# Graph layer: adjacency loaded as bf16 and transposed by DMA, mask moved into the exponent, two sets of accumulators, reordered prelude

### Which function is being tuned?

```python
hn = relu(layernorm(x))                       # 2048 x 256
gate_a = sigmoid(concat([adj @ hn, hn]) @ Wa.T + ba)
gate_b = sigmoid(concat([adj @ hn, hn]) @ Wb.T + bb)
h = hn @ W_sa
scores = (h @ a_left)[:, None] + (h @ a_right)[None, :]
e = where(adj != 0, exp(-leaky_relu(scores, 0.01)), 0)
x_a = (e / (e.sum(1) + 1e-5)) @ h
x_b = adj @ (hn @ W_gcnb) + b_gcnb
out = x + sigmoid(gate_a * x_a + gate_b * x_b)
```

### Which lines change?

- adj is loaded by DMAs from GpSimd's queue that cast it to bf16, in pieces of 256 rows x 1024 columns, and turned by DMA transposes from SBUF to SBUF on SyncE's queue; TensorE transposes no adj. VectorE copies the turned tile into adjT (float32r) in place of ScalarE.
- The mask is an addition: VectorE adds (turned == 0) to the left score divided by 2^64; ScalarE's Prelu multiplies by 2^64 and adds the right score, and Exp of the negative gives e with zeros where adj is 0. The clear and the predicated copy are gone. The high part moves from ScalarE to VectorE; GpSimd still forms the low part.
- The accumulators alternate between two sets of four PSUM banks; the attention sums are read from PSUM without a copy, and y has two buffers.
- The head vectors come from TensorE (W_sa transposed, then 4 small matmuls) in place of the broadcast DMA and the reductions.
- The prelude's order changes, the loops are unrolled, and the sums of the last two tiles are ordered so that all adj sums end before the attention sums.

The diff, cut:

```diff
-        a_all = sb("a_all", [2 * D])
...
-        dot_junk = sb("dot_junk", [D])
...
-        adj_acc, att_acc = bank[0:RB], bank[RB:2 * RB]
...
+        adj_acc = [bank[4:6], bank[0:2]]
+        att_acc = [bank[6:8], bank[2:4]]
...
+            def turn_piece(k):
+                slot = k % CAST_RING
+                sp.wait_ge(cast_loaded[slot], 16 * (k // CAST_RING + 1))
+                if k >= TURN_RING:
+                    sp.wait_ge(arg_ready, TILES_A_PIECE * (k - TURN_RING + 1))
+                    sp.wait_ge(adjT_ready, TILES_A_PIECE * (k - TURN_RING + 1))
+                for r in BOTH:
+                    sp.dma_start_transpose(adj_turned[:, k % TURN_RING, :, r * P:(r + 1) * P],
+                                           adj_cast[:, slot, r, :]).then_inc(piece_turned[k % TURN_RING], 16)
...
-            sp.dma_start(a_all[:, :], a_sa.broadcast_to([P, 2 * D])).then_inc(a_loaded, 16)
...
+            def load_piece(k):
+                s, half = divmod(k, HALVES)
+                if k >= CAST_RING:
+                    pool.wait_ge(piece_turned[(k - CAST_RING) % TURN_RING], 16 * RB * ((k - CAST_RING) // TURN_RING + 1))
+                cols_ = slice(half * HALF_COLS, (half + 1) * HALF_COLS)
+                pool.dma_start(adj_cast[:, k % CAST_RING], adj_rows[s, :, :, cols_]).then_inc(cast_loaded[k % CAST_RING], 16)
...
+            def low_part(n):
+                pool.wait_ge(e_hi_ready, n + 1)
+                if n >= RING:
+                    pool.wait_ge(tile_summed, n - RING + 1)
+                nc.gpsimd.tensor_tensor(e_lo[:, n % RING], score[:, n % SCORE_RING], e_hi[:, n % RING].bitcast(f32),
                                         ALU.subtract).then_inc(e_lo_ready, 1)
...
+            for n in range(ALL):
+                s, t = divmod(n, TILES)
+                if n % TILES_A_PIECE == 1 and piece(n) + 3 < PIECES:
+                    load_piece(piece(n) + 3)
+                if n + SPLIT < ALL:
+                    low_part(n + SPLIT)
+                if s >= 1 and t == SQUASH:
+                    centre(s - 1)
+                if s >= 1 and t == FINISH:
+                    finish(s - 1)
             nc.gpsimd.tensor_scalar(x_sb[:, JB - RB:JB, :], x_sb[:, JB - RB:JB, :], 1.0, 0.5,
                                     ALU.mult, ALU.add).then_inc(shifted, 1)
...
+            def leak(n):
+                act.wait_ge(arg_ready, n + 1)
                 for b in range(TB):
...
+                    j = n % TILES * TB + b
+                    last = nc.scalar.activation(score[:, n % SCORE_RING, b, :], score[:, n % SCORE_RING, b, :], ACT.Prelu,
+                                                bias=own[:, j, RIGHT:RIGHT + 1], scale=LIFT, alpha=SLOPE)
+                last.then_inc(leak_ready, 1)
...
+            def exponential(n):
+                act.wait_ge(leak_ready, n + 1)
+                nc.scalar.activation(score[:, n % SCORE_RING], score[:, n % SCORE_RING], ACT.Exp,
+                                     scale=-1.0).then_inc(e_ready, 1)
...
-            def select(s, t):
-                n = s * TILES + t
-                count = apart(dve, n + 1)
-                dve.wait_ge(exp_ready, count)
-                dve.wait_ge(e_zeroed, count)
-                dve.wait_ge(adjT_ready, count)
-                nc.vector.copy_predicated(e[:, t % ERING], staged[t % RING].bitcast(u16),
-                                          score[:, t % RING]).then_inc(e_ready, 1)
-                following = ahead_of(s, t, 2)
...
+            def argument(n):
+                s, t = divmod(n, TILES)
+                wait_piece(dve, n)
+                if t == 0:
+                    dve.wait_ge(left_ready, s * ROWS // GW + 1)
+                if n >= SCORE_RING:
+                    dve.wait_ge(e_lo_ready, n - SCORE_RING + 1)
+                left = left_all[:, s * ROWS:(s + 1) * ROWS].unsqueeze(1).broadcast_to([P, TB, ROWS])
+                nc.vector.scalar_tensor_tensor(score[:, n % SCORE_RING], turned(n), 0.0, left, ALU.is_equal,
+                                               ALU.add).then_inc(arg_ready, 1)
+            def take_adj(n):
+                wait_piece(dve, n)
+                if n >= RING:
+                    dve.wait_ge(tile_summed, n - RING + 1)
+                nc.vector.tensor_copy(adjT[:, n % RING], turned(n)).then_inc(adjT_ready, 1)
+            def high_part(n):
+                dve.wait_ge(e_ready, n + 1)
+                if n >= RING:
+                    dve.wait_ge(tile_summed, n - RING + 1)
+                nc.vector.tensor_copy(e_hi[:, n % RING], score[:, n % SCORE_RING]).then_inc(e_hi_ready, 1)
...
+            for n in range(ALL):
+                s, t = divmod(n, TILES)
+                if n + ARGUE < ALL:
+                    argument(n + ARGUE)
+                if n + SPLIT < ALL:
+                    take_adj(n + SPLIT)
+                if s >= 1 and t == TAKE:
+                    take_sums(s - 1)
+                    gate_logit(s - 1)
+                if s >= 1 and t == WEIGH:
+                    denominators(s - 1)
+                if s >= 1 and t == BLEND:
+                    gates(s - 1)
+                    weigh(s - 1)
+                    gate_conv(s - 1)
+                    blend(s - 1)
+                if n + SPLIT < ALL:
+                    high_part(n + SPLIT)
+            for r in BOTH:
+                take_sums(LAST, [r])
+                gate_logit(LAST, [r])
+            for r in BOTH:
+                gates(LAST, [r])
+                gate_conv(LAST, [r])
+            for r in BOTH:
+                denominators(LAST, [r])
+                weigh(LAST, [r])
+                blend(LAST, [r])
             dve.wait_ge(shifted, 1)
...
+            def head_vectors():
+                pe.wait_ge(cols_ready, 1)
+                pe.wait_ge(w_saT_ready, 1)
+                heads = cols[:, ROW_A:ROW_A + 4].rearrange("p (h k) -> p k h", h=2)
+                for c in range(DC):
+                    for k in range(DC):
+                        last = nc.tensor.matmul(small_out[:, 16 + 2 * c:18 + 2 * c], w_saT[:, k, c * P:(c + 1) * P],
+                                                heads[:, k, :], start=k == 0, stop=k == DC - 1)
+                last.then_inc(v_done, 1)
...
-            def transpose_tile(s, t):
-                n = s * TILES + t
-                pe.wait_ge(adj_loaded[t // LOAD], 16 * (s + 1))
-                if not isinstance(n, int) or n >= RING:
-                    pe.wait_ge(e_ready, n - RING + 1)
+                last.then_inc(left_spread, 1)
+            def wait_accumulators(s, acc_kind, r):
+                if s == 0:
+                    pe.wait_ge(left_ready, GROUPS)
+                    pe.wait_ge(hnT_lo_ready, DC * GROUPS)
+                elif s == 1:
+                    pe.wait_ge(unit_hi_taken, UNITS)
+                    pe.wait_ge(unit_lo_taken, UNITS)
+                elif acc_kind == 0:
+                    pe.wait_ge(conv_ready, RB * (s - 2) + r + 1)
...
+            def sum_adj(n, r):
+                s, t = divmod(n, TILES)
+                pe.wait_ge(adjT_ready, n + 1)
+                if n == 0:
+                    pe.wait_ge(unit_lo_taken, UNITS)
+                    pe.wait_ge(unit_hi_taken, UNITS)
+                    pe.wait_ge(consts_ready, 1)
+                if t == 0:
+                    wait_accumulators(s, 0, r)
...
+            for n in range(ALL - 2):
+                for r in BOTH:
+                    sum_adj(n, r)
+                for r in BOTH:
+                    last = sum_att(n, r)
                 last.then_inc(tile_summed, 1)
...
+            for r in BOTH:
+                for n in range(ALL - 2, ALL):
+                    sum_adj(n, r)
+            for r in BOTH:
+                for n in range(ALL - 2, ALL):
+                    sum_att(n, r)
```

More of the change, by code:

```diff
@@ new lines, in graph_layer @@
+        with ExitStack() as late:
+            conv = sb("conv", [RB, SUM], f32, late)
+            conv_gated = sb("conv_gated", [RB, D], f32, late)
+            mixed = sb("mixed", [RB, D], f32, late)
+            sig = sb("sig", [RB, D], f32, late)
+            y = sb("y", [2, RB, D], f32, late)
+        bank = [ctx.enter_context(nc.psum_tensor(f"bank{i}", [P, 512], f32)) for i in range(8)]
+        adj_acc = [bank[4:6], bank[0:2]]
+        att_acc = [bank[6:8], bank[2:4]]
+        hnT_out = bank[4:6]
@@ L153, in graph_layer @@
+        piece_turned = [sem(f"piece_turned{k}") for k in range(TURN_RING)]
         ident_cleared = sem("ident_cleared")
         ident_ready = sem("ident_ready")
-        ident_b_ready = sem("ident_b_ready")
         consts_ready = sem("consts_ready")
-        dve_steps = sem("dve_steps")
+        rows_turned = sem("rows_turned")
+        cols_ready = sem("cols_ready")
+        w_sa_turned = sem("w_sa_turned")
+        w_saT_ready = sem("w_saT_ready")
+        v_done = sem("v_done")
+        w_cols_ready = sem("w_cols_ready")
@@ L160, in graph_layer @@
         std_ready = sem("std_ready")
```

(241 more changed lines are left out.)

778 lines of the change are left out of this document (271 added, 507 removed).

### What does the profiler show before the change?

How to read it: one execution, slowest core, us unless ns; L and a number is a source line. 1 busy time by engine, 2 the same in 40 slices (tenths; PEclk the granted TensorE clock), 3 DMA queues, 4 the chain that set the end, 5 groups by cost and what they waited for, 6 DMA issues and landing times.

```text
span 224.4 us, 5502 instructions
## 1 busy us (share of the span) xinstructions
PE 209.4 (93%) x1817; PEld 206.4 (92%) x1817; DVE 183.2 (82%) x404; ACT 157.1 (70%) x349; POOL 144.7 (64%) x176
## 2 busy tenths in 40 slices
PE   7268998999999999999999999999999999999990
PEld 6258998999999999999999999999999999999990
DVE  3178887878998998799789978997999799879425
ACT  2333679879978677878786977788778767787602
POOL 2343317219867669866975897589569956986650
PEclk9966999999999999999999999999999999999999
DMA  5596000233333322730463055207331631100011
GB/s 133 176 374 229 4 0 0 90 97 100 93 101 103 106 73 81 221 110 9 123 204 93 0 151 176 93 0 227 100 93 47 207 105 61 47 3 0 0 50 47
DMA packets 14165, 22.05 MB, mean 98 GB/s; under 512 B 1093, under 2 KB 5833, under 8 KB 14153
## 3 DMA queue, kind: packets, MB, share of 16 engines
q1 hardware_dynamic: 13712, 21.76, 30.6%
q10 hardware_dynamic: 440, 0.14, 0.2%
HBM read 19.80 MB, written 2.10 MB: 98 GB/s over the span
## 4 chain that ended last, share of the span: by engine, by line
PE 89%; DMA 4%; DVE 4%; issue 1%; SPq 1%; ACT 0%; DVEq 0%; ACTq 0%
PE bank L909 14%; PE bank L915 14%; PE bank L910 14%; PE bank L917 14%; PE bank L916 13%; PE bank L849 11%; PE bank L886 7%; DMA a_all<-in_L_gnn_a_sa_dram 4%; PE bank L829 1%; DVE dot_junk L728 1%; PE bank L873 1%; DVE hnT_lo L609 1%; DVE mixed L705 0%; SPq L265 0%; DVE stats L590 0%
## 5 line engine op out<-in xcount | busy, mean ns | idle before, releaser
L347 POOL TENSOR_TENSOR e_lo<-e,e_hi 128x512 fp32r<-128x512 f32 x64 | 86.2, 1347 | 44.8 <-ACT e_hi L475 44.6
L634 DVE SCALAR_TENSOR_TENSOR score<-neg_sl,own 128x256 f32 (+1 forms) x128 | 83.2, 688 | 0.0
L915 PE MATMUL bank<-h_hi,e_hi 128*128 128x258 f32 x256 | 72.6, 284 | 0.0
L917 PE MATMUL bank<-h_hi,e_lo 128*128 128x258 f32 x256 | 72.2, 282 | 0.0
L916 PE MATMUL bank<-h_lo,e_hi 128*128 128x256 f32 x256 | 71.9, 281 | 0.0
L909 PE MATMUL bank<-g_hi,adjT 128*128 128x258 f32 x256 | 69.7, 293 | 0.0
L910 PE MATMUL bank<-g_lo,adjT 128*128 128x258 f32 x256 | 67.3, 283 | 0.0
L646 DVE COPY_PREDICATED e<-bank,score 128x512 f32<-128x512 uint16 x64 | 48.3, 755 | 15.8 <-ACT adjT L470 15.6
L470 ACT ACTIVATE adjT<-bank 128x512 fp32r<-128x512 bf16 x64 | 38.1, 595 | 31.4 <-PE bank L917 30.5
L460 ACT ACTIVATE score<-score,own 128x256 f32<-128x256 f32 x128 | 57.7, 501 | 0.9 <-DVE score L634 0.7
L916 PEld LDWEIGHTS bank<-h_lo,e_hi 128*128 128x128 f32 x256 | 48.6, 190 | 0.0
(11 more groups left out here) (74 smaller groups left out, 230.5 us busy)
## 6 DMA issues: line engine op xcount, KB each, us to landing
adj_sb<-in_adj_dram SPq DMA_DIRECT2D x32, 512.0 KB, 3.9
out_dram<-y SPq DMA_DIRECT2D x7, 256.0 KB, 2.2
x_sb<-in_x_dram SPq DMA_DIRECT2D x3, 512.0 KB, 11.6
x_sb<-in_x_dram SPq DMA_DIRECT2D x2, 256.0 KB, 2.9
w_sa_sb<-in_L_gnn_W_sa_dram SPq DMA_DIRECT2D x1, 256.0 KB, 6.8
a_all<-in_L_gnn_a_sa_dram SPq DMA_DIRECT2D x1, 256.0 KB, 9.8
w_cat<-in_L_gnn_W_gcnb_dram SPq DMA_DIRECT2D x1, 256.0 KB, 9.9
out_dram<-y SPq DMA_DIRECT2D x2, 128.0 KB, 1.7
```

What stands on the lines that cost most here:

```text
L347: nc.gpsimd.tensor_tensor(e_lo[:, t % RING], e[:, t % ERING], e_hi[:, t % RING].bitcast(f32), ALU.subtract).then_inc(e_lo_ready, 1)
L634: last = nc.vector.scalar_tensor_tensor(score[:, t % RING, b, :], neg_sl[:, rows], own[:, j, RIGHT99:RIGHT99 + 1], neg_sl01[:, rows], ALU. ...
L915: nc.tensor.matmul(att_acc[r][:, 0:SUM], hi, h_hi[:, j, :], start=first, stop=False)
L917: last = nc.tensor.matmul(att_acc[r][:, 0:SUM], lo, h_hi[:, j, :], start=False, stop=final)
```

### What were the times without the change?

| | |
|---|---|
| median time | 226.06 us |
| profiled execution, span | 224.4 us |
| TensorE (PE) busy | 209.4 us, 93% |
| VectorE (DVE) busy | 183.2 us, 82% |
| ScalarE (ACT) busy | 157.1 us, 70% |
| GpSimd (POOL) busy | 144.7 us, 64% |
| DMA | 22.05 MB, mean 98 GB/s |
| TensorE share of the chain that ended last | 89% |

### What happened to the run time?

Slower: a run takes 4.1% more time than it did.

The kernel after took 236.03 us (median of 4 runs, 234.48 to 238.69) against 226.47 us for the kernel before (225.72 to 227.23): ratio 1.0406, 95% interval 1.0341 to 1.0472. It is slower by 4%, where 210 us was forecast. The profiled execution of the kernel after is the longest of its four (238.69 us, span 236.6 us, some of it at a lower TensorE clock); the spans of the others were 232.4 to 234.0 us.

A forecast was written before the change was run, and what follows sets the result against it. TensorE was taken to set the main part's pace. From 226.06 us, 14.7 (transposes), 3 (earlier first product) and 1.3 (tail) came off, giving 207; 3 added for losses made 210 us, range 203 to 223.

The forecast's parts named there:

- Two copies of 512 columns at 0.4 to 0.6 us each: VectorE, each tile of the main part: the adjT and high-part copies it takes over, 0.4 to 0.6 us each.
- 2.3 to 3.0 us: VectorE's estimated time a tile in the main part: argument, two copies and some 0.5 us of block end.
- I add 3: 3 us added to the 207 us sum for VectorE's queue and a late first adj piece.
- the argument was put at 1.0 to 1.3 us: VectorE, each tile: two argument instructions of 0.69 us become one of 512 columns, allowed 1.0 to 1.3 us.
- The change takes 14.7 us of adj transposes away, if the others can follow a tile of 2.43 us: TensorE, main part: 0.23 us of transposes leaves each 2.66 us tile, 14.7 us over 64, if other engines keep up.
- The first product starts 3 us sooner: Prelude: head vectors from TensorE start the first product near 14.5 us instead of 17.82, 3 us sooner.
- The tail saves 1 to 1.5 us: Tail: adj sums that end earlier and no copy of the attention sums save 1 to 1.5 us.
- The strongest way to slower: DMA, or VectorE above 3 us a tile, near 232 us: Main part: DMA cast loads and transposes, or VectorE, make tiles 2.8 us or more, adding 24 us; slower 0.09.

### Why was the prediction wrong?

The prediction said 210 us (203 to 223) and a gain of 7%; the kernel took 236.03 us, 4% more than before.

**Main cause.** VectorE's copies and GpSimd's subtraction e_lo exclude each other, and the change put two copies a tile on VectorE. The copy to adjT stands behind the argument, and so starts while GpSimd is in e_lo. It takes 0.41 us when GpSimd is idle; its median in the kernel after is 1.51 us. Two runs show that this wait is what costs the time: in them the main part took 156.6 and 156.0 us, in the kernel after 177.8. With the copy to adjT put on ScalarE and nothing else changed the kernel took 210.5 us, 0.9307 of before (0.9258 to 0.9356). With GpSimd's subtraction cut to 8 of 256 columns (that work left out) and VectorE unchanged, the copy fell to a median of 0.44 us and the kernel to 214.19 us, 0.9506 of before. The Trainium skill's page "SBUF — State Buffer", section "SBUF: two separate sides", calls the port pair that the two engines share an exclusive lock: whichever starts first has it for its whole instruction. The traces agree: e_lo takes 1.28 us alone and 1.66 us when the argument started just before it, and a copy that comes behind ends 0.3 us after e_lo does.

**"Two copies of 512 columns at 0.4 to 0.6 us each."** This is the term that failed. Each is 0.42 us of work, so the size was right for an idle GpSimd; with the wait the adjT copy is 1.36 us on average and the e_hi copy 0.59 us, 1.95 us together where 0.8 to 1.2 was allowed. An ordinary tile of the kernel after runs on VectorE, from start to start, 0.34 us from e_hi to the argument, 0.60 from there to adjT and 1.43 to the next e_hi: 2.37 us. That alone would have fitted TensorE's 2.43 us. The rest comes where GpSimd has more than e_lo to do (sig, y, two instructions of the block's end) and at VectorE's own block end: one block ran from 108.17 to 131.63 us on VectorE, 23.46 us or 2.93 us a tile, and its tiles with sig and y took 2.8 and 3.5 us.

**"2.3 to 3.0 us" for VectorE's tile, and "I add 3".** The 2.93 us lies inside that sum's range, but by luck: the argument was put at 1.0 to 1.3 us and took 0.69, which covers about half of what the copies lacked. And a tile at the upper end of the range, 3.0 against 2.43 us, costs 36 us over 64 tiles; the forecast charged 3 us for it and for a late first piece together. The main part lost 22.3 us against 64 tiles of 2.43 us.

The rows of before could have told it. The argument's mean there was 0.69 us for 256 columns, for which the prediction allowed as if every instance were a little slowed. By itself that group reads (min/median/max in ns):

```profile
L634 DVE SCALAR_TENSOR_TENSOR score<-neg_sl,own x128: 462/476/1409, 34.4 to 208.1; 128x256 f32 x96, 128x256 f32<-128x256 f32 x32
```

and at one place in its timeline, VectorE first, then GpSimd:

```profile
125.97 1.37 DVE L634 SCALAR_TENSOR_TENSOR score<-neg_sl,own 128x256 f32 x1
...
125.77 1.29 POOL L347 TENSOR_TENSOR e_lo<-e,e_hi 128x512 fp32r<-128x512 f32 x1 [0.56 <-ACT e_hi L475]
```

Half took at most 0.48 us, some 1.4 us, behind an e_lo that had begun. A mean of 0.69 us was made of two populations. The predicated copy of the kernel before, whose mask came from PSUM, took 0.73 to 0.78 us in all 64 cases and did not wait; the change replaced it by copies that do.

**"The change takes 14.7 us of adj transposes away, if the others can follow a tile of 2.43 us."** The first half was right, the condition was not met. With the copy to adjT on ScalarE the sums took 156.6 us from the first adj matmul to the last attention matmul, against 168.7 us in the kernel before and 177.8 us in the kernel after; 64 tiles of 2.43 us would be 155.5.

**"The first product starts 3 us sooner" and shortens the prelude.** It started at 12.9 us, not 17.82, but the sums began at 52.5 us in the profiled execution, and at 48.2 to 50.5 us in the traces of kernels whose prelude differs little, against 49.8 us before. The lead was lost on the way: the waits of TensorE show 2.4 us for the low part of w_cat, 1.9 us for a bank that h_lo held and 1.5 us for own, where the kernel before waited 0.2 us for own and for the others not at all. That the new order of the prelude causes it is argued from these rows; no run took it apart.

**"The tail saves 1 to 1.5 us."** From the last attention matmul's start to the end it was 5.9 us before and 6.3 us after; 5.2 us with the copy on ScalarE. So the kernel after had none of it.

**"The strongest way to slower: DMA, or VectorE above 3 us a tile, near 232 us."** The second half is what happened: VectorE at 2.93 us a tile in a full block, the main part at 2.78 us a tile on average, though I gave slower only 0.09. The 4 us above 232 match the gains in the prelude and the tail that did not come (3 and 1.3 us). The first half did not happen: with 13 of 16 pieces of adj neither loaded nor turned, the main part stayed at 177.8 us and the kernel took 236.74 us.

Two of my own refinements fell. I held that a form with two inputs would escape the wait: with adjT written by such an instruction the kernel took 252.31 us, 1.1186 of before, and the instruction 1.77 us. I held that a copy walked with a step would escape it: it took 1.76 us (0.62 alone) and the kernel 242.42 us. The Trainium skill's page "SBUF — State Buffer", section "Who interferes with whom", has both in the lock, two inputs from SBUF and copies in the mode that uses two ports; the Trainium skill's page "VectorE: DVE Perf Modes", section "What auto-detection actually checks", asks for even or equal outermost dimensions there, which the stepped copy has, and not for a step of one. The traces agree with the waits. Free of them were the predicated copy of the kernel before, whose mask came from PSUM, and a reciprocal of four numbers, 0.18 us inside an e_lo; a one-input copy from SBUF to SBUF that is free no run here shows.

### What carries over to other kernels?

Before an instruction is given to VectorE, look at what GpSimd runs at that moment of the tile: a copy between SBUF tiles or a form with two SBUF inputs pays what is left of GpSimd's instruction, and ended 0.3 us behind it in these traces. Read min, median and max of such a group and lay the two engines' timelines side by side, because the wait is counted as busy time and a mean hides it. Then look at the engine that is free: the copy of 0.62 us on ScalarE never waited beside GpSimd, and made the kernel 25 us faster than the one of 0.42 us on VectorE. And when an estimate of the second engine reaches above the pace of the first, price its upper end over all tiles before the forecast is made.

### What did the runs show of the hardware that was not expected?

- A small instruction waits as long as a large one, and not every kind waits. In the kernel with adjT on ScalarE, adding 1 to four numbers a partition took 1.26 us beside e_lo (0.16 alone) and ended with it. The reciprocal behind it took 0.18 us inside the next e_lo, and a product of two SBUF tiles of two numbers waited again, 0.87 us (0.16 alone). VectorE, then GpSimd:

```profile
193.83 1.26 DVE L581 TENSOR_SCALAR one_plus<-exp_neg 128x4 f32<-128x4 f32 x1
195.12 0.18 DVE L583 RECIPROCAL gate<-one_plus 128x4 f32<-128x4 f32 x1
...
195.46 0.87 DVE L603 TENSOR_TENSOR att_scale<-gate,inv_den 128x2 f32<-128x2 f32 x1
...
193.52 1.54 POOL L306 TENSOR_TENSOR e_lo<-score,e_hi 128x512 fp32r<-128x512 f32 x1 [0.36 <-DVE e_hi L562]
...
195.02 1.29 POOL L306 TENSOR_TENSOR e_lo<-score,e_hi 128x512 fp32r<-128x512 f32 x1
```

- It goes both ways, and the engine that waits can stay out for several instructions of the other. Where both copies of a tile were made slower (0.6 us alone, the kernel at 253.85 us), an e_lo that began at 85.30 us took 3.96 us while VectorE ran one instruction behind another until 88.26; then an argument took 5.51 us while GpSimd ran e_lo, sig, e_lo and y one behind another, from 89.97 to 94.33 us:

```profile
89.37 5.51 DVE L545 SCALAR_TENSOR_TENSOR score<-adj_turned,left_all 128x512 f32<-128x512 bf16 x1 [1.11 <-POOL e_lo L306]
...
85.30 3.96 POOL L306 TENSOR_TENSOR e_lo<-score,e_hi 128x512 fp32r<-128x512 f32 x1 [2.70 <-DVE e_hi L559]
```

- DMA transposes of 128 x 1024 bf16 from SBUF to SBUF landed 2.9 us after their issue (median), and leaving out 26 of 32, with 13 of 16 cast loads, did not change the length of the main part.
